# Placing edges: the first step of 28 columns is turned into slots and scattered in four parts of seven

**Profile.** How to read it: one execution, slowest core, us unless ns; L and a number is a source line. 1 busy time by engine, 2 the same in 40 slices (tenths; PEclk the granted TensorE clock), 3 DMA queues, 4 the chain that set the end, 5 groups by cost and what they waited for, 6 DMA issues and landing times. The chain is left out here.

```text
span 3066.5 us, 71889 instructions
## 1 busy us (share of the span) xinstructions
PE 2088.0 (68%) x24833; PEld 1727.1 (56%) x24833; DVE 1870.6 (61%) x5327; ACT 1186.5 (39%) x1896; POOL 2073.6 (68%) x2135
## 2 busy tenths in 40 slices
PE   4666555555554047477788877778777778988886
PEld 4566555554454034256656655556555657777775
DVE  8888767777774039454454444454445477777775
ACT  3444333433332045232233332233332256666554
POOL 1777777777777733377777777777777537777772
PEclk7555555555555569789999989999989969999998
DMA  2000000000000020232222222222222122222221
GB/s 101 4 3 3 3 3 3 3 3 3 3 3 3 3 52 0 55 48 55 56 55 49 55 47 56 55 54 51 55 46 56 45 41 29 30 26 30 30 28 20
DMA packets 217163, 97.16 MB, mean 32 GB/s; under 512 B 194238, under 2 KB 197668, under 8 KB 216736
## 3 DMA queue, kind: packets, MB, share of 16 engines
q0 software_dynamic: 63904, 47.85, 9.3%
q1 hardware_dynamic: 152824, 44.10, 6.3%
q10 hardware_dynamic: 260, 2.56, 0.2%
HBM read 69.77 MB, written 24.97 MB: 31 GB/s over the span
## 5 line engine op out<-in xcount | busy, mean ns | idle before, releaser
L275 POOL DMA_INDIRECT slots<-record,slot_i x784 | 759.9, 969 | 305.5 <-issue 246.6
L1629 POOL DMA_INDIRECT feattwo<-table,index x800 | 757.4, 947 | 257.8 <-issue 237.9
L1519 PE MATMUL agg_pstwo<-aparttwo,basistwo 128*125 128x256 f32 x1600 | 447.5, 442 | 215.2 <-DVE aparttwo L1348 159.1
L1519 PEld LDWEIGHTS agg_pstwo<-aparttwo,basistwo 128*125 128x125 f32 x1600 | 343.9, 222 | 315.0 <-issue 251.4
L1886 POOL DMA_INDIRECT t_far<-t_nodes,t_index x296 | 359.5, 1215 | 90.3 <-issue 90.3
L535 PE MATMUL lookup<-places,hot_t 128*128 128x75 f32 x1568 | 344.2, 408 | 109.2 <-ACT hot_t L601 109.2
L1348 DVE TENSOR_TENSOR aparttwo<-feattwo,factorstwo 128x1024 f32<-128x1024 f32 x200 | 243.2, 1216 | 273.1 <-DMA feattwo<-table,index 266.6
L535 PEld LDWEIGHTS lookup<-places,hot_t 128*128 128x128 f32 x1568 | 326.3, 315 | 131.5 <-issue 131.5
L1437 ACT COPY aggtwo<-agg_pstwo 125x1024 f32<-125x1024 f32 x200 | 202.4, 1012 | 484.5 <-PE agg_pstwo L1519 484.5
L1537 PE MATMUL rows_pstwo<-aggtwo,wttwo 125*64 125x64 f32 x9728 | 295.2, 222 | 51.7 <-ACT aggtwo L1443 18.6
L1537 PEld LDWEIGHTS rows_pstwo<-aggtwo,wttwo 125*64 125x64 f32 x9728 | 289.5, 138 | 69.5 <-issue 69.2
(11 more groups left out here) (325 smaller groups left out, 3636.1 us busy)
## 6 DMA issues: line engine op xcount, KB each, us to landing
feattwo<-table,index POOLq DMA_INDIRECT x800, 2.5
x_slots<-x_part SPq DMA_DIRECT2D x25, 512.0 KB
apart<-x_slots SPq DMA_DIRECT2D x400, 32.0 KB
slots<-record,slot_i POOLq DMA_INDIRECT x784, 2.1
slots<-zeros SPq DMA_DIRECT2D x1, 5544.0 KB, 21.9
t_far<-t_nodes,t_index POOLq DMA_INDIRECT x296
apart_o<-x_slots SPq DMA_DIRECT2D x208, 8.0 KB
rec<-slots SPq DMA_DIRECT2D x12, 224.0 KB, 2.5
```

The source lines that it names most:

```text
L275: pool.indirect_dma_start(slots, bass.IndirectOffsetOnAxis(ap=slot_i[:, u, j:j + 1], axis=0), record[:, u, j, :], None).then_inc(sent[u], 16)
L1519: last = nc.tensor.matmul(agg_ps[:K, at, j * NQ * F:(j + 1) * NQ * F], basis[:, i % 2, j, :], apart[:, i % 2, j].rearrange("p q f -> p (q ...
L1629: pool.indirect_dma_start(feat[:, h.feat, j, :], None, table, bass.IndirectOffsetOnAxis(ap=index[:, h.feat, j:j + 1], axis=0)).then_inc(ca ...
```

**Old kernel.**

| | before |
|---|---|
| median of 3 runs (lowest to highest) | 3066.96 us (3065.79 to 3073.33) |
| profiled execution, its own time | 3068.28 us |
| span in the profile | 3066.5 us |
| busy: PE, DVE, ACT, POOL | 68%, 61%, 39%, 68% of the span |
| granted clock of TensorE, mean | 0.772 of full speed |

**Task.**

```python
def spline_conv(x, row, col, basis, idx, W, b):
    N = x.shape[0]
    Fout = W.shape[2]
    z = jnp.einsum('ni,kio->nko', x, W).reshape(N * K, Fout)
    gathered = z[col[:, None] * K + idx]
    msg = jnp.einsum('es,eso->eo', basis, gathered)
    out = jax.ops.segment_sum(msg, row, num_segments=N)
    deg = jax.ops.segment_sum(jnp.ones_like(msg[:, 0]), row, num_segments=N)
    return out / jnp.maximum(deg, 1.0)[:, None] + b
...
basis, idx = spline_basis(pseudo)
h = jax.nn.elu(spline_conv(ones, row, col, basis, idx, stn1_w, stn1_b))
h = jax.nn.elu(spline_conv(h, row, col, basis, idx, stn2_w, stn2_b))
h = jax.nn.elu(h @ stn3_w + stn3_b)
t = h @ stn4_w + stn4_b
basis2, idx2 = spline_basis(jnp.clip(pseudo + t[col] - t[row], 0.0, 1.0))
y = spline_conv(x, row, col, basis2, idx2, conv_w, conv_b)
out = layernorm(x + y)
```

**Modification.** The first step alone is turned into slots after each of its four looks, seven columns at a time, and each part raises `rec_ready`; GpSimd scatters the seven columns of a part when it is there. All later steps are as before, with `rec_ready` counted three higher; GpSimd's loop begins with the second half of the first chunk. `slots_of` gets a start and a length; each operation of it works on the columns `js`.

```diff
-            with pool.Fori(0, CHUNKS) as it:
-                for u in range(2):
-                    hold(pool, rec_ready, it * 2 + u + 1, held["pool"])
+            def scatter(u, j):
+                pool.indirect_dma_start(slots, bass.IndirectOffsetOnAxis(ap=slot_i[:, u, j:j + 1], axis=0),
+                                        record[:, u, j, :], None).then_inc(sent[u], 16)
+
+            for cc in range(CN):
+                hold(pool, rec_ready, cc + 1, held["pool"])
+                for j in range(cc * C, (cc + 1) * C):
+                    scatter(0, j)
+            with pool.Fori(0, CHUNKS - 1) as it:
+                for u in (1, 0):
+                    hold(pool, rec_ready, it * 2 + (CN + 2 - u), held["pool"])
                     for j in range(SC):
-                        pool.indirect_dma_start(...)
+                        scatter(u, j)
+            hold(pool, rec_ready, 2 * CHUNKS - 1 + CN, held["pool"])
+            for j in range(SC):
+                scatter(1, j)
...
-            def slots_of(s, u):
-                e = bass.ds(s * SC, SC)
-                t = ch.did(nc.vector.tensor_tensor(rank[:, :], found[:, :, 0], within[:, :], ALU.add))
+            def slots_of(s, u, c0=0, n=SC):
+                e, js = bass.ds(s * SC + c0, n), slice(c0, c0 + n)
+                t = ch.did(nc.vector.tensor_tensor(rank[:, js], found[:, js, 0], within[:, js], ALU.add))
...
-                    if cc == CN - 1:
+                    if first and u == 0:
+                        ch.need(t)
+                        slots_of(0, 0, cc * C, C)
+                    elif cc == CN - 1:
                         ch.need(t)
                         slots_of(it * 2 + u, u)
```

More of the change, by code:

```diff
@@ L270, in _ @@
             pool.wait_ge(cleared, 16)
-            with pool.Fori(0, CHUNKS) as it:
-                for u in range(2):
-                    hold(pool, rec_ready, it * 2 + u + 1, held["pool"])
+            def scatter(u, j):
[8 more added lines that the diff above has]
+                    hold(pool, rec_ready, it * 2 + (CN + 2 - u), held["pool"])
                     for j in range(SC):
-                        pool.indirect_dma_start(slots, bass.IndirectOffsetOnAxis(ap=slot_i[:, u, j:j + 1], axis=0),
-                                                record[:, u, j, :], None).then_inc(sent[u], 16)
+                        scatter(u, j)
+            hold(pool, rec_ready, 2 * CHUNKS - 1 + CN, held["pool"])
+            for j in range(SC):
+                scatter(1, j)
         @block.vector
@@ L409, in slots_of @@
                 ch.need(t)
-                tr = ch.did(nc.vector.tensor_copy(rank_i[:, :], rank[:, :]))
-                tb = ch.did(nc.vector.tensor_scalar(beyond[:, :], rank[:, :], 0.0, None, ALU.is_ge))
+                tr = ch.did(nc.vector.tensor_copy(rank_i[:, js], rank[:, js]))
+                tb = ch.did(nc.vector.tensor_scalar(beyond[:, js], rank[:, js], 0.0, None, ALU.is_ge))
                 ch.need(tb)
-                ch.did(nc.vector.tensor_scalar(q_i[:, :], rank_i[:, :], 3, None, ALU.arith_shift_right))
@@ L414, in slots_of @@
-                ch.did(nc.vector.tensor_scalar(part_i[:, 0, :], rank_i[:, :], Q - 1, None, ALU.bitwise_and))
-                tq = ch.did(nc.vector.tensor_scalar(part_i[:, 1, :], rank_i[:, :], MQ - 1, None, ALU.bitwise_and))
-                ts = ch.did(nc.vector.tensor_tensor(far[:, :], beyond[:, :], found[:, :, 1], ALU.mult))
+                ch.did(nc.vector.tensor_scalar(q_i[:, js], rank_i[:, js], 3, None, ALU.arith_shift_right))
+                ch.did(nc.vector.tensor_scalar(part_i[:, 0, js], rank_i[:, js], Q - 1, None, ALU.bitwise_and))
@@ L417, in slots_of @@
+                tq = ch.did(nc.vector.tensor_scalar(part_i[:, 1, js], rank_i[:, js], MQ - 1, None, ALU.bitwise_and))
+                ts = ch.did(nc.vector.tensor_tensor(far[:, js], beyond[:, js], found[:, js, 1], ALU.mult))
                 ch.need(tq)
-                ch.did(nc.vector.tensor_copy(qf[:, :], q_i[:, :]))
+                ch.did(nc.vector.tensor_copy(qf[:, js], q_i[:, js]))
                 ch.need(ts)
-                t = ch.did(nc.vector.tensor_tensor(far[:, :], far[:, :], found[:, :, 2], ALU.add))
@@ L421, in slots_of @@
-                ch.did(nc.vector.scalar_tensor_tensor(out=beyond[:, :], in0=found[:, :, 2], scalar=0.5, in1=beyond[:, :],
+                t = ch.did(nc.vector.tensor_tensor(far[:, js], far[:, js], found[:, js, 2], ALU.add))
+                ch.did(nc.vector.scalar_tensor_tensor(out=beyond[:, js], in0=found[:, js, 2], scalar=0.5, in1=beyond[:, js],
                                                       op0=ALU.is_gt, op1=ALU.max))
                 ch.need(t)
-                t = ch.did(nc.vector.tensor_tensor(mini_i[:, :], far[:, :], qf[:, :], ALU.add))
+                t = ch.did(nc.vector.tensor_tensor(mini_i[:, js], far[:, js], qf[:, js], ALU.add))
@@ L425, in slots_of @@
                 ch.need(t)
-                ch.did(nc.vector.tensor_scalar(part_i[:, 2, :], mini_i[:, :], NM - 1, None, ALU.bitwise_and))
-                t = ch.did(nc.vector.tensor_scalar(part_i[:, 3, :], mini_i[:, :], 4, None, ALU.arith_shift_right))
+                ch.did(nc.vector.tensor_scalar(part_i[:, 2, js], mini_i[:, js], NM - 1, None, ALU.bitwise_and))
+                t = ch.did(nc.vector.tensor_scalar(part_i[:, 3, js], mini_i[:, js], 4, None, ALU.arith_shift_right))
                 ch.need(t)
-                t = ch.did(nc.vector.tensor_copy(part[:, :, :], part_i[:, :, :]))
+                t = ch.did(nc.vector.tensor_copy(part[:, :, js], part_i[:, :, js]))
@@ L430, in slots_of @@
                 ch.need(t)
-                ch.did(nc.vector.scalar_tensor_tensor(out=near[:, :], in0=part[:, 0, :], scalar=float(ST), in1=base_at[:, e],
+                ch.did(nc.vector.scalar_tensor_tensor(out=near[:, js], in0=part[:, 0, js], scalar=float(ST), in1=base_at[:, e],
                                                       op0=ALU.mult, op1=ALU.add))
-                t = ch.did(nc.vector.scalar_tensor_tensor(out=part[:, 3, :], in0=part[:, 2, :], scalar=float(MQ * ST),
-                                                          in1=part[:, 3, :], op0=ALU.mult, op1=ALU.add))
+                t = ch.did(nc.vector.scalar_tensor_tensor(out=part[:, 3, js], in0=part[:, 2, js], scalar=float(MQ * ST),
+                                                          in1=part[:, 3, js], op0=ALU.mult, op1=ALU.add))
@@ L436, in slots_of @@
                 ch.need(t)
-                t = ch.did(nc.vector.scalar_tensor_tensor(out=part[:, 3, :], in0=part[:, 1, :], scalar=float(ST),
-                                                          in1=part[:, 3, :], op0=ALU.mult, op1=ALU.add))
+                t = ch.did(nc.vector.scalar_tensor_tensor(out=part[:, 3, js], in0=part[:, 1, js], scalar=float(ST),
+                                                          in1=part[:, 3, js], op0=ALU.mult, op1=ALU.add))
                 ch.need(t)
-                t = ch.did(nc.vector.scalar_tensor_tensor(out=part[:, 3, :], in0=part[:, 3, :], scalar=float(BASE),
-                                                          in1=near[:, :], op0=ALU.add, op1=ALU.subtract))
+                t = ch.did(nc.vector.scalar_tensor_tensor(out=part[:, 3, js], in0=part[:, 3, js], scalar=float(BASE),
+                                                          in1=near[:, js], op0=ALU.add, op1=ALU.subtract))
@@ L442, in slots_of @@
                 ch.need(t)
-                t = ch.did(nc.vector.tensor_tensor(part[:, 3, :], part[:, 3, :], beyond[:, :], ALU.mult))
+                t = ch.did(nc.vector.tensor_tensor(part[:, 3, js], part[:, 3, js], beyond[:, js], ALU.mult))
                 dve.wait_ge(rec_free, s + 1)
                 ch.need(t)
-                ch.did(nc.vector.tensor_tensor(slot_i[:, u, :], part[:, 3, :], near[:, :], ALU.add))
-                ch.did(nc.vector.tensor_scalar(record[:, u, :, A0:A0 + D],
-                                               edge_attr[:, bass.ds(s * (SC * D), SC * D)].rearrange("p (t d) -> p t d", d=D),
+                ch.did(nc.vector.tensor_tensor(slot_i[:, u, js], part[:, 3, js], near[:, js], ALU.add))
@@ L449, in slots_of @@
+                ch.did(nc.vector.tensor_scalar(record[:, u, js, A0:A0 + D],
+                                               edge_attr[:, bass.ds(s * (SC * D) + c0 * D, n * D)].rearrange("p (t d) -> p t d", d=D),
                                                float(KS - 1), None, ALU.mult))
-                nc.vector.tensor_scalar(record[:, u, :, ROW], row[:, e], float(MID + 1), None, ALU.add)
+                nc.vector.tensor_scalar(record[:, u, js, ROW], row[:, e], float(MID + 1), None, ALU.add)
@@ L451, in slots_of @@
                 for word, of in ((COL, col_f), (CLO, col_lo), (CHI, col_hi)):
-                    last = nc.vector.tensor_scalar(record[:, u, :, word], of[:, e], 1.0, None, ALU.mult)
```

(1 more changed line is left out.)

**Outcome.** Run time stayed within half a per cent, up by 0.15%.

Over 20 runs each, the changed kernel took 3076.41 us (median; 3069.24 to 3080.76) and the kernel before 3071.01 us (3065.79 to 3077.82). The ratio is 1.0015, with a 95% interval of 1.0008 to 1.0022: slower by about 4.6 us (2.5 to 6.8); the medians themselves differ by 5.4 us. The profiled execution of the changed kernel has a span of 3078.2 us.

The account below looks back on a forecast made before the run. The scatter on POOL was taken as the bound. 11.1 us more slot work, less a filled 3.01 us wait, makes the second record 8 us late and POOL's resume about 7: 3067 + 7 = 3074 us, between 3065 and 3081.

Parts of the forecast that it names:

- the early start brings nothing: Scatter on POOL: first part ready near 43 us instead of 62, but POOL only waits longer in front of the second record.
- VectorE's extra slot work: DVE, ahead of the second record: turning the step into slots four times, 3 x 3.7 = 11.1 us more.
- the extra work fills VectorE's wait in front of the third look: DVE's third look: its 3.01 us wait for the lookup is filled by the added work.
- no later wait helps: DVE's later waits hang on the looks just before them and move along, so they fill nothing.
- the price of a slot work: DVE, turning columns into slots: 3.7 us each time, three times more, 11.1 us in all.
- a second record 8 us late: DVE's second record: net 8 us late, near 105 us, where before it came near 97 us.
- a resume 7 us late: POOL's scatter, second step: resumes about 7 us later than before, having waited for the second record.
- 3074 from 3067 us, plus 7: Whole kernel: end of the scatter stage and all behind it move by 7 us, 3067 + 7 = 3074 us.
- the operations are mostly fixed cost: DVE, turning a step into slots: the 3.7 us are mostly fixed cost of small operations.
- The later records came in time again: After the second record POOL runs without a stop, since DVE has some 6 us to spare in a step.

**Why the prediction was right, and one term too large.**

The main cause: turning the first step into slots in four parts instead of one gives VectorE 9.5 us more work ahead of the second record, the one that the second step of 28 columns needs. That record comes 6.6 us late (its last operation on VectorE begins at 103.19 us instead of 96.59), and GpSimd, which has to have it, resumes 5.3 us late, however soon it did the first step. The end of the scatter moves by 5.8 us, and the kernel was measured 4.6 us slower (ratio 1.0015, 1.0008 to 1.0022).

That the early start brings nothing was forecast and held. GpSimd began 19.3 us sooner and then waited 25.0 us. When it was made to wait for all four parts, so that it began 25.7 us later than in the changed kernel, the kernel took 1.0016 times the time before, as much as with the early start, and the scatter ended only 0.8 us later. Just 1.3 us could have been won: before, the second record's work ended at 96.77 us, and a DMA that waits for a record follows 0.8 us after it (103.38 to 104.20 in the changed kernel), so GpSimd could have gone on at 97.6 us, and did at 98.86.

That VectorE's extra slot work (the operations that turn a part into slots) is the cost held as well. With only GpSimd's code in its new form and the slot work done once, the ratio was 1.0004 (0.9995 to 1.0013); with two parts instead of four, 1.0001 (0.9992 to 1.0011). With four parts, but the second step turned into slots ahead of the counts and the allotment of the next chunk, that record's last operation began at 95.76 us and GpSimd resumed at 96.76, 2.1 us sooner than before; the work put off then made it wait 5.55 us for the third record. That the extra work fills VectorE's wait in front of the third look, and that no later wait helps, was forecast and held: the wait of 3.01 us vanished, and those in front of the sixth and the eighth look stayed at 0.98 and 3.00 us.

What was too large is the price of a slot work. The prediction took 3.7 us for each of the three that were added, 11.1 us; the four of seven columns took 13.1 us against 3.60 us for the one of 28, so 9.5 us were added. It gave a second record 8 us late where 6.6 us were measured, a resume 7 us late where it was 5.3, and 3074 from 3067 us, plus 7, where the runs have plus 4.6 (2.5 to 6.8). That 3074 is within 2.4 us of the measured 3076.41 is in part luck: the 3067 us that it started from, the median of three runs, was 4 us below that of 20 (3071.01), which offset the delay that was too large. That the operations are mostly fixed cost was right: a quarter of the columns still took about nine tenths of the time. The Trainium skill, "VectorE: DVE Perf Modes", section "The TRN2 errata", says that VectorE's operations on data in SBUF pay a fixed extra cost for each instruction; these rows fit that (3.18 to 3.34 us against 3.60), but do not tell how much of the fixed cost is this extra.

The later records came in time again, as forecast. VectorE's spare time shrank, its waits for a free half of the record falling from 123.9 to 94.5 us, but not for the late record: with two parts, where the second record was only 1.1 us late, they fell as far, to 95.2 us. What took that time stands in the last section. From the second step to the last DMA it took 969.9 us before and 970.4 us after; that half a microsecond lies in the 756 DMAs themselves (732.5 and 733.0 us busy), and why they took longer is open.

**What to carry to other kernels.**

When a producer keeps a slower consumer fed, look at the consumer's second need before giving it the first one sooner: if the second comes just in time, an early start only moves the wait behind the first piece. Splitting small operations into parts multiplies their fixed cost, on the engine that makes the next piece, at the moment when it has no lead; a part is nearly free only where it falls into a wait of that engine. Putting off work from in front of the second record only moved the wait to the third. Making that work shorter, which would bring both records sooner, was not tried.

**What the runs showed that was not expected.**

VectorE's loop over the later chunks got slower at one spot, though no instruction in it was added. Waits of DVE in the first 1,100 us (line, releaser, total us, times, longest), before, as changed, with only GpSimd's code in its new form, and with the first step in two parts:

```profile
DVE hi_mask L383 <- issue: 3.8, 11, 0.4
```

```profile
DVE hi_mask L395 <- issue: 35.1, 23, 3.1
```

```profile
DVE hi_mask L394 <- issue: 3.8, 11, 0.4
```

```profile
DVE hi_mask L395 <- issue: 32.1, 11, 3.1
```

The loop has 12 turns and so turns back 11 times: with two parts, each of the 11 waits took 2.9 us in the mean instead of 0.35. The queue that brings instructions moved more over the same executions (packets, MB and share in the page of before, of the changed kernel, of the kernel with only GpSimd's code in its new form):

```profile
q14 instruction: 26, 0.21, 0.0%
```

```profile
q14 instruction: 83, 0.68, 0.1%
```

```profile
q14 instruction: 27, 0.22, 0.0%
```

With two parts it moved 82 packets. In these four kernels both grow only where straight code was added to VectorE in front of its loop. The Trainium skill, "Runtime: NRT & Kernel Launch", section "Instruction fetch mechanics", says that a taken branch to code outside the fetched window has to fetch it first; the 57 more packets and the 3 us agree with it, but that this is the cause is not shown: no run here moved the code alone. It cost the kernel nothing that could be seen: with two parts the kernel took 1.0001 times the time before, and in the changed kernel VectorE's waits for a free half of the record shrank by 29.4 us while these grew by 31.3.
